# Half chunks at both ends of a macaron block, and its feed-forward parts placed anew

## The edit

- Chunk 0 goes through its load, norm and first FFN in two sets of two tiles each; chunk 3 goes so through its output product, norm, second FFN and store. A set's place is given by `set_tiles(k, u)`.
- `keep_busy(11)` puts eleven products of the identity with itself at TensorE's start.
- The norm of chunk 1 ahead of its first FFN moves from GpSimd to VectorE; chunk 2 is turned for its first FFN before the loop.
- The first FFN of chunks 2 and 3 lies in the links of chunks 0 and 1; the second FFN of chunk 0 lies whole in those of chunk 2, that of chunk 1 in those of chunk 3. The second FFN of chunk 2 begins in the last link; its other three up products and its down products stand after it, among the steps of chunk 3.
- In the loop VectorE takes the statistics of the norm one or two links after the residual addition, no longer right behind it.
- Half of the `proj` loads go out from ScalarE's queue, the other loads in a new order; the clearing of `proj_padded` comes earlier.

```diff
+END = TILES[-1]
+A_SETS = ((0, 0, TILES[0] // 2), (0, TILES[0] // 2, TILES[0])) + tuple((c, 0, TILES[c]) for c in range(1, NC))
+B_SETS = tuple((c, 0, TILES[c]) for c in range(NC - 1)) + ((NC - 1, 0, END // 2), (NC - 1, END // 2, END))
+SETS = (A_SETS, A_SETS, B_SETS)
...
+        def set_tiles(k, u):
+            c, a, b = SETS[k][u]
+            return c, range(a, b), slice(a * P, b * P)
...
+            def keep_busy(times):
+                for _ in range(times):
+                    pe.matmul(W0B[:, 0:P], ident[:, :], ident[:, :], start=True, stop=True)
...
+            def fill_first(c, s):
+                u = set_of(c + 2)
+                if s == 0 and c == 0:
+                    ffn_up(0, u, 0, GC)
+                if s == 0 and c == 1:
+                    wait(pe, hidden_ready[0], NI * u)
+                    turn_normed(0, u, GB)
+                if s == 1 and c == 0:
+                    ffn_up(0, u, 1, GA)
+                if s == 1 and c == 1:
+                    wait(pe, x1_ready, u)
+                    turn_attn(0, GC)
+                    wait(pe, v_ready, 2)
+                    ffn_up(0, u, 0, GA)
...
+            def fill_fourth(s):
+                if s == 0:
+                    wait(pe, hidden_ready[1], NI)
+                    ffn_up(1, 1, 0, GA)
+                if s == 1:
+                    wait(pe, x3_ready, 1)
+                    turn_attn(2, GC)
+                    ffn_up(1, 1, 1, GB)
+                if s == 2:
+                    out_product(2, GC)
+                    wait(pe, hidden_ready[1], NI + 1)
+                    ffn_up(1, 1, 2, GA)
...
+                if s == 7:
+                    ffn_down(1, 1, 3, GA)
+                    wait(pe, x2_ready, 3)
+                    ffn_up(1, 2, 0, GC)
...
             pe.wait_ge(ident_set, 1)
+            keep_busy(11)
...
             turn_normed(0, 0, GA)
+            turn_normed(0, 1, GB)
...
-            for i, bank in enumerate((W0A, W0B, GB, GC)):
+            pe.wait_ge(b1_ready, 1)
+            for i, bank in enumerate((W0A, W0B, GC, SO)):
                 ffn_up(0, 0, i, bank)
+            for i, bank in enumerate((W1B, GA, GB)):
+                ffn_up(0, 1, i, bank)
...
             for i in range(NI):
-                ffn_down(0, 0, i, W1B)
-            pe.wait_ge(b1_ready, 1)
-            turn_normed(0, 1, SO)
...
+                ffn_down(0, 0, i, W0B)
+            turn_normed(0, 2, GC)
+            for i in range(NI):
+                ffn_down(0, 1, i, SO)
+            for i, bank in enumerate((W1B, GA, GB)):
+                ffn_up(0, 2, i, bank)
...
             mix(HEADS * NC - 1)
-            pe.wait_ge(hidden_ready[1], NI * (NC - 2) + 2)
+            ffn_up(1, NC - 2, 1, GB)
+            pe.wait_ge(feat_ready, HEADS * NC)
+            ffn_up(1, NC - 2, 2, W0A)
+            pe.wait_ge(hidden_ready[1], NI * (NC - 2) + 1)
+            turn_attn(NC - 1, GC)
+            ffn_up(1, NC - 2, 3, W0B)
+            out_product(NC - 1, SO)
+            out_product(NC, GC)
+            pe.wait_ge(x3_ready, NC - 2)
             for i in range(NI):
                 ffn_down(1, NC - 2, i, GA)
-            turn_attn(NC - 1, GC)
-            out_product(NC - 1, SO)
             turn_normed(2, NC - 1, GB)
...
-                if s == 2 and old:
+                if s == 2 and c:
                     attn_residual(c - 1, GC)
...
+                if s == 3 and c == 3:
+                    attn_stats(2)
+                if s == 4 and c in (1, 2):
+                    attn_stats(c - 1)
```

More of the change, by code:

```diff
@@ L192, in tokens, with normed_before, set_of, load_proj @@
             return slice(0, TILES[c] * P)
-        VECTOR_NORM = {(0, 0), (1, 0), (2, NC - 1)}
+        def set_tiles(k, u):
+            c, a, b = SETS[k][u]
+            return c, range(a, b), slice(a * P, b * P)
+        def normed_before(k, u, on_vector):
+            return sum(b - a for v, (_, a, b) in enumerate(SETS[k][:u]) if (v in VECTOR_SETS[k]) == on_vector)
+        def set_of(c):
+            return c + 1
+        def load_proj(eng, half):
+            for term in (HI_HI, LO_HI, HI_LO):
+                first = half * KROWS + term
+                eng.dma_start(proj_rows[first:(half + 1) * KROWS:TERMS, :, :],
+                              proj.rearrange("h d f -> d h f")).then_inc(w_loaded[W_PROJ], 16)
         block = ctx.enter_context(nc.Block())
@@ L213, in move_qk, with store @@
                     spread_rows(qk_lo, g, LO_HI)
-            def store(c):
-                wait(sp, x3_ready, c + 1)
-                sp.dma_start(out_tiles[:, rows(c), :], x3[:, c % 2, 0:TILES[c], :]).then_inc(stored[c % 2], 16)
+            def store(u):
+                c, tiles, _ = set_tiles(2, u)
+                wait(sp, x3_ready, u + 1)
+                sp.dma_start(out_tiles[:, FIRST[c] + tiles.start:FIRST[c] + tiles.stop, :],
+                             x3[:, c % 2, tiles.start:tiles.stop, :]).then_inc(stored[c % 2], 16)
             def load_x(c):
                 sp.dma_start(x_in[:, rows(c), :], x_tiles[:, rows(c), :]).then_inc(x_loaded[c], 16)
[L222 to L226, removed]
             def move_ones(slot):
@@ L255, in _, with turn_normed @@
-            store(NC - 2)
-            store(NC - 1)
+            for c in range(1, NC):
+                move_qk(c)
+            for u in range(NC + 1):
+                store(u)
             for i in range(2):
-                sp.wait_ge(stored[i], 16 * ((NC + 1 - i) // 2))
+                sp.wait_ge(stored[i], 16 * ((NC + 1 - i) // 2 + (1 if i == (NC - 1) % 2 else 0)))
         @block.tensor
         def _(pe):
[L263 to L267, removed]
+            def turn_normed(k, u, bank):
+                c, tiles, _ = set_tiles(k, u)
+                for n, t in enumerate(tiles):
+                    if u in VECTOR_SETS[k]:
+                        wait(pe, xn_ready[k], normed_before(k, u, True) + n + 1)
@@ L276, in ffn_up @@
                 if i == 0:
[L277 to L285, removed]
+                    wait(pe, xn_lo[k], u + 1)
@@ new lines, in ffn_up, with ffn_down @@
+                pe.matmul(bank[:, part], w1_hi[:, cols], xnT_hi[k][:, part], start=True, stop=False)
+                pe.matmul(bank[:, part], w1_lo[:, cols], xnT_hi[k][:, part], start=False, stop=False)
+                pe.matmul(bank[:, part], w1_hi[:, cols], xnT_lo[k][:, part], start=False, stop=True).then_inc(hidden_sum[f], 1)
+            def ffn_down(f, u, i, bank):
+                _, tiles, _ = set_tiles(2 * f, u)
+                wait(pe, hidden_ready[f], NI * u + i + 1)
+                for t in tiles:
@@ new lines, in fill_before @@
+                u = set_of(c + 2)
+                if s == 5 and c < 2:
+                    ffn_down(0, u, 1, GC)
+                if s == 5 and c == 2:
+                    wait(pe, v_ready, c + 2)
+                    ffn_up(1, 0, 3, GA)
+                if s == 5 and c == 3:
+                    ffn_down(1, 1, 1, GA)
+            def fill_first(c, s):
+                u = set_of(c + 2)
+                if s == 0 and c == 0:
[11 more added lines that the diff above has]
+                if s == 2:
+                    if c == 0:
+                        wait(pe, x1_ready, u)
+                    else:
+                        wait(pe, xn_lo[0], u + 1)
+                    turn_normed(1, u - 1, GB)
+                if s == 2 and c == 1:
+                    out_product(0, GC)
+                    wait(pe, hidden_ready[0], NI * u + 1)
+                    ffn_up(0, u, 1, GA)
+                if s == 3:
+                    qk_product(u - 1, 0, GB)
+                    if c == 0:
+                        wait(pe, hidden_ready[0], NI * u + 1)
+                    else:
+                        wait(pe, x2_ready, 1)
+                    qk_product(u - 1, 1, GC)
+                    wait(pe, hidden_ready[0], NI * u + 2)
+                    ffn_up(0, u, 2, GA)
+                if s == 4:
+                    wait(pe, hidden_ready[0], NI * u + 3)
+                    v_product(c + 1, GA)
+                    wait(pe, qk_lo_ready, 2 * (c + 1) + 1)
+                    ffn_up(0, u, 3, GB)
+                    wait(pe, qk_lo_ready, 2 * (c + 1) + 2)
+                    ffn_down(0, u, 0, GC)
+                if s == 5:
+                    ffn_down(0, u, 2, GC)
+                if s == 6:
+                    ffn_down(0, u, 3, GC)
+                if s == 7 and c == 1:
+                    wait(pe, v_ready, 3)
+                    turn_normed(2, 0, GA)
@@ L520, in _ @@
+            pe.wait_ge(hidden_ready[1], NI * (NC - 1) + 2)
+            ffn_up(1, NC, 3, W1B)
+            pe.wait_ge(xn_lo[2], NC + 1)
             for i in range(NI):
-                ffn_down(1, NC - 1, i, GC)
+                ffn_down(1, NC - 1, i, SO)
+            pe.wait_ge(x3_ready, NC - 1)
+            for i in range(NI):
+                ffn_down(1, NC, i, GA)
         @block.scalar
         def _(act):
-            def normed_hi(k, c, bank):
```

(141 more changed lines are left out.)

452 lines of the change are left out of this document (228 added, 224 removed).

## What the kernel has to compute

```python
def _L0_attn_ref(x, w_qkv, w_out, b_out, proj):     # b, n, d, f = 4, 512, 128, 128; 8 heads; blocks of 32 tokens
    q, k, v = jnp.split(x @ w_qkv.T, 3, axis=-1)     # then cut into (b, head, block, 32, 16)
    qp = jax.nn.elu(jnp.einsum('bhcsd,hdf->bhcsf', q, proj)) + 1.0
    kp = jax.nn.elu(jnp.einsum('bhcsd,hdf->bhcsf', k, proj)) + 1.0
    kv = jnp.einsum('bhcsf,bhcsd->bhcfd', kp, v)
    num = jnp.einsum('bhcsf,bhcfd->bhcsd', qp, kv)
    z = 1.0 / (jnp.einsum('bhcsf,bhcf->bhcs', qp, kp.sum(axis=3)) + 1e-08)
    out = (num * z[..., None])                       # heads put side by side again
    return out @ w_out.T + b_out

def _L0_ffn_ref(hidden_states, W1, b1, W2, b2):      # 128 -> 512 -> 128
    return relu(hidden_states @ W1 + b1) @ W2 + b2

x = L0_attn_x                                        # 2048 tokens of 128 numbers, float32
x = x + 0.5 * _L0_ffn_ref(_layernorm(x), W1, b1, W2, b2)
x = x + _L0_attn_ref(_layernorm(x), w_qkv, w_out, b_out, proj)
x = x + 0.5 * _L0_ffn_ref(_layernorm(x), W1, b1, W2, b2)
```

## The kernel as it stood

| what | value |
|---|---|
| median of the runs | 166.78 us |
| the profiled execution's own time | 165.46 us |
| its span | 163.7 us |
| mean granted clock of TensorE | 0.917 |
| TensorE (PE) busy | 128.5 us, 78% |
| VectorE (DVE) busy | 90.9 us, 56% |
| ScalarE (ACT) busy | 82.5 us, 50% |
| GpSimd (POOL) busy | 75.6 us, 46% |

### Profiler output for the unedited kernel

The page is one execution under the profiler, slowest core; times in us unless marked ns, Lnnn a source line. Parts: engine busy times, 40 slices in busy tenths (PEclk is TensorE's granted clock), DMA queues, the critical chain, the costliest instruction groups (busy, mean ns, idle before and its releaser), DMA issues.

```text
span 163.7 us, 4342 instructions
## 1 busy us (share of the span) xinstructions
PE 128.5 (78%) x1845; PEld 101.3 (62%) x1845; DVE 90.9 (56%) x225; ACT 82.5 (50%) x130; POOL 75.6 (46%) x74
## 2 busy tenths in 40 slices
PE   0389667955899993999998999686998479943791
PEld 0268655844668972677885886564885367931691
DVE  4660387367748559769519656965446840254101
ACT  3125326441698464578747658855657434211240
POOL 3339428997801787907941920794000750005000
PEclk9999968997899999699999999999999656996599
DMA  5868000594007200004600002460002000020001
GB/s 169 231 96 207 2 2 0 183 255 79 0 4 287 104 4 0 4 0 163 227 4 0 6 0 68 165 223 5 0 4 64 4 0 4 0 64 0 0 0 64
DMA packets 10618, 11.02 MB, mean 67 GB/s; under 512 B 740, under 2 KB 6888, under 8 KB 10600
## 3 DMA queue, kind: packets, MB, share of 16 engines
q1 hardware_dynamic: 10592, 10.75, 21.9%
q10 hardware_dynamic: 8, 0.00, 0.0%
HBM read 2.36 MB, written 1.05 MB: 21 GB/s over the span
## 4 chain that ended last, share of the span: by engine, by line
PE 32%; issue 30%; POOL 19%; DVE 11%; ACT 4%; DMA 2%; POOLq 0%; DVEq 0%
POOL xn L821 8%; PE G L286 6%; POOL v_blocks L845 5%; PE wide L309 4%; POOL rstd L814 4%; DVE stats L645 3%; PE wide L278 2%; PE G L270 2%; PE wide L286 2%; POOL x_b L825 2%; ACT expo L553 2%; PE wide L279 2%; PE wide L280 2%; DMA x_in<-in_L_attn_x_dram 2%; DVE x L705 2%
## 5 line engine op out<-in xcount | busy, mean ns | idle before, releaser
L682 DVE SCALAR_TENSOR_TENSOR feat<-expo,wide 128x1024 f32<-128x1024 f32 x32 | 38.8, 1219 | 24.5 <-ACT expo L553 24.5
L553 ACT ACTIVATE expo<-wide,minus_one 128x1024 f32<-128x1024 f32 x32 | 35.5, 1114 | 18.7 <-PE wide L309 18.6
L814 POOL TENSOR_TENSOR rstd<-var_eps,minus_half 128x4 f32<-128x4 f32 x12 | 13.4, 1114 | 63.4 <-DVE var_eps L656 63.4
L309 PE MATMUL wide<-qk_packed,proj_padded 128*128 128x512 f32 x64 | 24.8, 473 | 5.0 <-DVE feat L682 5.0
L286 PE MATMUL G<-w,hidden 128*128 128x128 f32 x224 | 27.9, 277 | 0.0
L286 PEld LDWEIGHTS G<-w,hidden 128*128 128x128 f32 x224 | 26.8, 191 | 1.1
L536 ACT ACTIVATE hidden<-G,b_cols 128x512 f32<-128x512 f32 x24 | 16.5, 688 | 7.9 <-PE G L280 7.5
L845 POOL TENSOR_TENSOR v_blocks<-v_rows,own_block 128x2176 f32<-128x2176 f32 x4 | 15.6, 3888 | 8.1 <-ACT v_rows L547 8.1
L320 PE MATMUL SO<-feat 128*32 128x32 f32 x1024 | 16.1, 204 | 3.9 <-DVE feat L682 3.7
L821 POOL TENSOR_SCALAR xn<-x,mean,rstd 128x128 f32<-128x128 f32 x24 | 18.7, 794 | 0.6
L320 PEld LDWEIGHTS SO<-feat 128*32 128x32 f32 x1024 | 14.3, 118 | 4.6 <-issue 4.1
(11 more groups left out here) (88 smaller groups left out, 183.3 us busy)
## 6 DMA issues: line engine op xcount, KB each, us to landing
qk_packed<-qk_hi SPq DMA_DIRECT2D x16, 256.0 KB, 2.6
qk_packed<-qk_lo SPq DMA_DIRECT2D x8, 256.0 KB, 3.2
x_in<-in_L_attn_x_dram SPq DMA_DIRECT2D x4, 256.0 KB, 5.8
qk_packed<-sixteenth SPq DMA_DIRECT2D x2, 512.0 KB, 6.6
out_dram<-x SPq DMA_DIRECT2D x4, 256.0 KB, 2.3
w<-in_L_ffn_W_dram SPq DMA_DIRECT2D x2, 256.0 KB, 3.8
proj_rows<-in_L_attn_proj_dram SPq DMA_DIRECT2D x6, 64.0 KB, 2.7
wqkv_rows<-in_L_attn_w_qkv_dram SPq DMA_DIRECT2D x1, 192.0 KB, 3.1
```

What stands on the lines that cost most here:

```text
L309: mm = pe.matmul(wide[n % 2][:, s, tokens(c)], proj_padded[:, s, h, :], qk_packed[:, c % 2, h, tokens(c)], start=True, stop=True)
L553: nc.scalar.activation(expo[:, n % 2, :, tokens(c)], wide[n % 2][:, :, tokens(c)], ACT.Exp, bias=minus_one[:, 0:1]).then_inc(exp_done, 1)
L682: nc.vector.scalar_tensor_tensor(out=feat[:, n % FEAT_BUFS, :, tokens(c)], in0=expo[:, n % 2, :, tokens(c)], scalar=1.0, in1=wide[n % 2][: ...
L814: nc.gpsimd.tensor_tensor(rstd[k][:, 0:n], var_eps[k][:, 0:n], minus_half[:, 0:n], ALU.pow).then_inc(rstd_ready[k], 1)
```

## A guess before measuring

TensorE's program order was taken to bound most of the kernel, a chain through all engines both ends. Head 3, loop 3 and tail 4.5 us off sum to 10.5: 166.8 to 156.3, said as 156.5 us, between 151.5 and 161.5.

## On the chip

The kernel now needs 9.5% less time.

The changed kernel takes 149.51 us (median of 11 executions, 148.4 to 150.18); the kernel before took 165.85 us beside it (median of 10). The medians lie 16.3 us apart; the ratio is 0.9055, 95% interval 0.9013 to 0.9097. The forecast was 156.5 us with a range of 151.5 to 161.5, so the direction was right and the gain was larger than the range held.

What follows compares the result with a forecast made beforehand.

Steps and rivals of the forecast that it cites:

- The head: Start of the kernel to the first score product: closing TensorE's first wait takes 3 us off.
- the two waits: TensorE in the head: 2.68 us for chunk 1's low part nearly goes; 3.69 us before the first score product stays.
- should dip less: Head: with the gap before chunk 1 closed, TensorE's clock dips less; no separate size, within the 3 us.
- The loop: Links of the chunks: relief of chunk 1, a charge for chunk 3 and fewer stalls, net 3 us off.
- the links of chunk 1 would be relieved: Loop: chunk 1's links are full, and a second FFN's four up products leave them, about 3 to 5 us.
- The work that came to chunk 3's stretch: Loop: chunk 3's stretch, 10.43 busy of 14, has room for much of the incoming work; charged 2 us.
- moving statistics away from a min/max takes stalls away: Loop, VectorE: statistics no longer sit ahead of a min/max, which takes some stalls away; no separate size.
- The tail: End of the kernel: new order of chunk 2's FFN products and halves of chunk 3 take 4.5 us off.
- The other two terms: Tail: new order of the products saves some 3 us; halves of chunk 3 save another 1.5 to 2 us.
- The way to the other side: Loop: TensorE waits on ScalarE's relu, half a microsecond in some 24 links, ending at 168 us; slower by over 2%: 0.03.

## Looking back

### Why the prediction had the direction right and the size wrong

The kernel went from 165.85 to 149.51 us; forecast was 156.5. The main cause of the 16.3 us is the half chunks at both ends, above all at the start: with chunk 0 in one set again the changed kernel takes 156.61 us (7.1 us more), and with chunk 3 in one set 151.66 us in its fastest execution (2.2 us more) and some 154.1 in the others, at a lower granted clock. Next come TensorE's clock late in the kernel, worth 3.7 us when identity products keep it up in the kernel before, and the order of the tail, some 4 us by an estimate below. Of the 7.1 us, up to 2.1 (an estimate) are one VectorE subtraction that without the halves falls under a GpSimd copy and takes 2.28 us in place of 0.17. Halves alone in the kernel before were not tried, so what they give without the new order is not known.

**The head, forecast at 3 us less, gave 8.7.** The steps on the two waits held. The first, 2.68 us for chunk 1's low part, fell to 0.15 us. The second, 3.69 us before the first score product, was to stay because the chain behind chunk 1's FFN is as long as before. Its record fell to 1.71 us, but a wait of 1.69 us for the transfer of q and k now stands ahead of it, and from chunk 1's residual on VectorE to the first score product it is 4.97 us where it was 4.58. The step that failed was the size put on the clock ("should dip less"), which gave about 4.5 us, and on chunk 0's own start, which gave 1.6: the 3 us have room for little more than the first wait. When each step begins, in us:

| step | before | after | after, chunk 0 whole |
|---|---|---|---|
| chunk 0's first up product | 9.54 | 7.95 | 9.47 |
| chunk 0's first down product | 14.79 | 10.89 | 13.89 |
| chunk 1's first up product | 21.85 | 15.43 | 20.74 |
| q and k products | 27.81 | 19.68 | 26.31 |
| chunk 1's residual on VectorE | 34.27 | 25.18 | 31.80 |
| first score product | 38.85 | 30.15 | 37.61 |

Half a chunk is loaded, normed and copied sooner (1.6 us). Chunk 0's up products run at the higher clock (2.3 us). The residual, statistics and norm of its first half run under TensorE's work on the other (the residual at 13.0 us, 18.8 before), so the wait ahead of chunk 1 goes (2.5 us). Chunk 1's up products run at the higher clock as well, without the wait for a copy behind them (1.7 us). A quarter of chunk 1's down products is done ahead of q and k (1.0 us), and 0.4 us come back at the end. Counted the other way, TensorE's idle time up to the first score product went from 14.5 us (38.85 less 24.37 busy) to 5.4 us (30.15 less 24.75); 4.87 us of the latter busy time are identity products, so idle and filled time together fell by 4.2 us. Real work took 24.4 us before and 19.9 after: the other 4.5 us, about half of the gain, are rate.

**The rate was missed because the profile's clock row hides it.** The prediction looked for the clock's loss in the gap between chunk 0 and chunk 1. A larger loss lay earlier: in the kernel before the granted clock reads 1.00 from 0 to 20 us, while its 512-column products between 9.5 and 15 us start 0.43 us apart, 1.2 GHz. The Trainium skill, "TensorE: Matmul & The Clock Gate", section "What's actually happening", gives a clock of two levels and has the array begin at the lower one; the distances agree (0.43 and 0.24 us), the profile's clock row does not show it at the start. Yet rate alone was worth nothing where other engines bound the head: identity products put into the kernel before raised the rate and left it no faster, at 166.73 us, since TensorE then waited 4.95 us in place of 2.68. In the changed kernel, taking them out cost 1.3 us of the head.

**No single engine was the bound.** In the kernel before with the identity products, an earlier low part of chunk 1 on VectorE (166.17 us), and then GpSimd relieved of chunk 1's norm too (166.77 us), gave nothing either: each earlier engine met the next one's queue. Of what was tried, only splitting the chunk shortened the chain through all of them.

**The loop, forecast at 3 us less, was 2.1 us longer.** That the links of chunk 1 would be relieved was right in direction (29.9 to 27.3 us, 2.6 for 3 to 5). They were not as full as the prediction read them: its 27.31 us busy of 28 are of a stretch from 68 to 96 us, and in these links, from 61.4 to 91.3 us, TensorE was busy for 26.33 of 29.9 us. The work that came to chunk 3's stretch was charged 2 us and cost nothing to be seen (18.31 and 18.37 us). Against the 17.10 us of the kernel before with its clock kept up it cost 1.3 us, and the clock, 0.83 before and 1.00 after, gave these back. The step that failed was that moving statistics away from a min/max takes stalls away. Between chunks 1 and 2 the statistics of chunk 3's x1 still stood ahead of a min/max, and now also ahead of the low part that TensorE's next product needs. TensorE stood 4.30 us and came back at half rate, and chunk 2's links went from 24.6 to 30.7 us. With these statistics one link later the kernel takes 146.08 us, 3.4 less, and the loop of the profiled execution 91.7 us against 94.7 before. That execution is 1.3 us under its kernel's median, so by the median the loop is an estimated 1.7 us under the kernel before and not the 3 us that were forecast.

**The tail, forecast at 4.5 us less, gave 9.1.** The mechanism was right: the last mixing product and the attention's turn no longer wait behind chunk 2's FFN, and its down products fill the wait for the norm. The step that failed was the clock, which had no term: identity products in the idle places of the kernel before, with its order unchanged, gave 3.7 us, 2.4 of them in the tail (29.59 to 27.15). The other two terms were too small. With chunk 3 in one set the tail is 24.66 us, some 1.5 of which are products at half rate, so 23.2 at full rate, an estimate. The new order is then worth 4.0 us (27.15 to 23.2), forecast at 3, and the halves 2.7 (23.2 to 20.47), forecast at 1.5 to 2; the fastest execution with chunk 3 in one set, 2.2 us above the changed kernel, is near the latter. No run has the order alone.

**The way to the other side**, that TensorE would wait on ScalarE's relu in every link and lose it all, did not happen: the links of chunks 0 and 1 became shorter and those of chunk 3 stayed as long.

### What to carry to other kernels

Where a kernel begins or ends in a chain through several engines, try splitting the first and last piece of work before speeding up any one engine: the halves take time of statistics, copies and residual out of the chain, and on TensorE a closed gap can pay twice, once as waiting and once as rate. Read TensorE's rate from the distance between equal products, at the start of a kernel above all. When work is moved between steps, look in the order of every engine's program at what now stands ahead of the operand that TensorE takes next; one misplaced set of statistics cost 3.4 us here.

### What the runs showed of the hardware

A VectorE subtraction of two 128x4 tiles, 0.17 us as a rule, took 1.59 us in the changed kernel and 2.28 us with chunk 0 whole, and both times ended with GpSimd's v copy (78.76 + 1.59 = 80.35 against 76.44 + 3.89 = 80.33; 35.71 against 35.69). The kernel before has it too, on its path to the first score product (35.90 + 1.05 = 36.95 against 33.05 + 3.88 = 36.93):

```profile
33.05 3.88 POOL L845 TENSOR_TENSOR v_blocks<-v_rows,own_block 128x2176 f32<-128x2176 f32 x1
...
35.90 1.05 DVE L649 TENSOR_TENSOR gap<-stats 128x4 f32<-128x4 f32 x1
```

With the statistics late it came after that copy and took 0.17 us. The Trainium skill, "SBUF — State Buffer", section "Who interferes with whom", says that a VectorE instruction with two SBUF inputs contends with a GpSimd instruction that reads SBUF, and that the one that comes second is blocked until the other is done; both tiles and both operands of the copy lie in SBUF, and the ends agree to 0.02 us. The trace does not bear this out for every GpSimd instruction that reads SBUF. In the changed kernel the same subtraction took 0.17 us in the middle of GpSimd's norm, which reads one SBUF tile:

```profile
24.90 3.12 POOL L1007 TENSOR_SCALAR xn<-x_in,mean,rstd 128x128 f32<-128x128 f32 x4
...
26.81 0.17 DVE L798 TENSOR_TENSOR gap<-stats 128x4 f32<-128x4 f32 x1
```

No run took the copy away, so the cause rests on these times.

The granted clock in the profile's rows can read 1.00 while TensorE runs at half rate. This is the kernel before, with the columns of the busy times above; its 512-column products start 0.43 us apart up to 14.8 us:

```profile
10.00:20.00 10.00, 9.18 (x48) 7.77 (x47) 2.47 (x13) 3.79 (x7) 7.14 (x7) 1.00 0.54 107
```
